# Labeler sums transposed by VectorE in 32x32 squares, and row block 0 loaded in three pieces, in a fused conditional-LoRA kernel

**Trace summary.** One profiled execution on the slowest core, in us unless ns is written; L12 is line 12 of the kernel. 1 busy time (PEld: TensorE's weight loads), 2 busy tenths in 40 slices (PEclk: granted clock), 3 DMA queues, 4 the chain that ended last, 5 costly groups with the idle time before them and its releaser, 6 DMA issues.

```text
span 72.6 us, 1064 instructions
## 1 busy us (share of the span) xinstructions
PE 69.3 (95%) x401; PEld 62.1 (86%) x401; DVE 41.1 (57%) x108; ACT 26.1 (36%) x64; POOL 0.8 (1%) x8
## 2 busy tenths in 40 slices
PE   5999999999999999999999999999999999999960
PEld 2389899999999999999998988888888887889940
DVE  0094489999999800199009999946159960303200
ACT  5270866995896233332253000005050000305020
POOL 4000000000000000000000000000000000000000
PEclk9999999999999999999999999999999999999999
DMA  0999999995000000000000000000009600000942
GB/s 7 315 330 311 399 311 311 360 409 160 0 0 0 0 0 0 0 9 9 0 0 0 0 0 0 0 0 0 0 0 337 236 15 0 0 0 0 353 152 72
DMA packets 3717, 7.43 MB, mean 102 GB/s; under 512 B 544, under 2 KB 800, under 8 KB 3712
## 3 DMA queue, kind: packets, MB, share of 16 engines
q1 hardware_dynamic: 3712, 7.37, 29.1%
HBM read 5.27 MB, written 2.10 MB: 101 GB/s over the span
## 4 chain that ended last, share of the span: by engine, by line
PE 95%; ACT 1%; issue 0%
PE ps L484 93%; PE ps L529 1%; PE ps L516 1%; ACT xy L301 1%
## 5 line engine op out<-in xcount | busy, mean ns | idle before, releaser
L484 PE MATMUL ps<-x_hi,mn_hi 128*128 128x512 f32 (+1 forms) x36 | 13.5, 375 | 0.0
L484 PE MATMUL ps<-x_hi,mn_lo 128*128 128x512 f32 (+1 forms) x36 | 13.2, 367 | 0.0
L484 PE MATMUL ps<-x_lo,mn_hi 128*128 128x512 f32 (+1 forms) x36 | 13.2, 366 | 0.0
L484 PE MATMUL ps<-mn_lo,x_hi 128*128 128x296 f32 x32 | 9.5, 298 | 0.0
L484 PE MATMUL ps<-mn_hi,x_lo 128*128 128x296 f32 x32 | 9.5, 298 | 0.0
L484 PE MATMUL ps<-mn_hi,x_hi 128*128 128x296 f32 x32 | 9.5, 298 | 0.0
L484 PE MATMUL ps<-r_hi,l_hi 128*128 128x288 f32 (+1 forms) x32 | 7.9, 340 | 0.0
L484 PEld LDWEIGHTS ps<-x_hi,mn_lo 128*128 128x128 f32 x36 | 6.8, 188 | 1.2
L484 PEld LDWEIGHTS ps<-x_lo,mn_hi 128*128 128x128 f32 x36 | 6.8, 189 | 1.0
L484 PEld LDWEIGHTS ps<-x_hi,mn_hi 128*128 128x128 f32 x36 | 6.8, 188 | 1.0
L484 PE MATMUL ps<-r_lo,l_hi 128*128 128x288 f32 (+1 forms) x32 | 7.6, 329 | 0.0
(11 more groups left out here) (77 smaller groups left out, 107.1 us busy)
## 6 DMA issues: line engine op xcount, KB each, us to landing
xy<-in_x SPq DMA_DIRECT2D x8, 256.0 KB, 4.9
out<-xy SPq DMA_DIRECT2D x7, 256.0 KB, 2.5
lr_raw<-in_lr SPq DMA_DIRECT2D x3, 592.0 KB, 5.8
lr_raw<-in_lr0r SPq DMA_DIRECT2D x1, 320.0 KB, 3.1
lr_raw<-in_lr0f SPq DMA_DIRECT2D x1, 272.0 KB, 2.8
aw_raw<-in_aw SPq DMA_DIRECT2D x1, 272.0 KB, 5.2
b_raw<-in_b SPq DMA_DIRECT2D x1, 256.0 KB, 3.5
out<-xy SPq DMA_DIRECT2D x2, 128.0 KB, 1.7
```

Source lines behind the costliest of these rows:

```text
L484: return nc.tensor.matmul(to, stationary, moving, start=start, stop=stop)
```

**Old kernel.**

- time, median of 3 (lowest to highest): 74.16 us (73.99 to 74.37)
- profiled execution, its own time: 74.36 us
- its span in the trace: 72.6 us, 1064 instructions
- PE busy: 69.3 us (95%), 401 matmuls
- PEld (weight loads, overlapping PE): 62.1 us (86%)
- DVE busy: 41.1 us (57%)
- ACT busy: 26.1 us (36%)
- chain that ended last: PE 95%, ACT 1%

**Reference program.**

```python
def _L0_cond_ref(x, language_ids, W, Wr, A, B):     # experts
    base = jnp.einsum('btd,od->bto', x, W)
    logits = jnp.einsum('btd,ed->bte', x, Wr) + one_hot(language_ids) * 5.0
    topw, topi = jax.lax.top_k(logits, 2)
    weights = jax.nn.softmax(topw, axis=-1)
    gates = jnp.sum(jax.nn.one_hot(topi, 8) * weights[..., None], axis=-2)
    h = jnp.einsum('btd,erd->bter', x, A)
    return base + 2.0 * jnp.einsum('bter,bte,eor->bto', h, gates, B)

def _L1_cond_ref(x, labeler_index, W, lora_A, lora_B_w):     # labelers
    base = jnp.einsum('bsi,oi->bso', x, W)
    low = jnp.einsum('bsi,bir->bsr', x, lora_A[labeler_index])
    return base + 0.5 * jnp.einsum('bsr,or->bso', low, lora_B_w)

x = x + _L0_cond_ref(x, itok_B_0_7, ...)
x = x + _L1_cond_ref(x, itok_B_0_2, ...)
```

**Patch.** The labelers' sums are no longer copied three times and transposed by TensorE. VectorE transposes them in squares of 32x32 straight into an SBUF tile `lowT_raw` (four instructions a chunk), ScalarE writes the high part twice, and VectorE the remainder once. Row block 0 comes in three pieces: the columns from 384 of its right factor with left block 2, then left blocks 3, 1 and 0, then the first 384 columns of the right factor. Row block 1 is issued once the first piece is in, block 2 once the third is, block 3 and `b0` once block 1 is, and `x` once block 2 is. The order of TensorE's matmuls of block 0, and of the splits that feed them, follows the pieces. One of the two short warm-up matmuls is dropped.

```diff
-    WARMUPS, SHORT_WARMUPS = 7, 2
-    assert D == 512 and N == 512 and ER == P and E == 8 and RW - CUT <= N
...
-        low_x3 = sb("low_x3", [P, TILES, 3, R1])
+        lowT_raw = sb("lowT_raw", [R1, CH, N])
...
-        NEAR = 2 * P
-        FAR = D - NEAR
...
+        piece_b, piece_l, piece_a = slice(CUT, RW + P), slice(RW + P, RW + D), slice(0, CUT)
+        l0_place = {2: 0, 3: 1, 1: 2, 0: 3}
...
+        def l0_raw(j):
+            return lr_raw[:, 0, RW + l0_place[j] * P:RW + (l0_place[j] + 1) * P]
...
-            sp.dma_start(lr_raw[:, 0, NEAR + CUT:], lr0f).then_inc(first_in, 16)
-            sp.dma_start(lr_raw[:, 0, 0:NEAR + CUT], lr0r).then_inc(rest_in, 16)
-
+            sp.dma_start(lr_raw[:, 0, piece_b], lr0b).then_inc(b_in, 16)
+            sp.dma_start(lr_raw[:, 0, piece_l], lr0l).then_inc(l_in, 16)
+            sp.dma_start(lr_raw[:, 0, piece_a], lr0a).then_inc(a_in, 16)
+
+            sp.wait_ge(b_in, 16)
             sp.dma_start(lr_raw[:, 1, :], lr[0]).then_inc(lr_in[1], 16)
-            sp.wait_ge(first_in, 16)
+            sp.wait_ge(a_in, 16)
             sp.dma_start(lr_raw[:, 2, :], lr[1]).then_inc(lr_in[2], 16)
-            sp.wait_ge(rest_in, 16)
+            sp.wait_ge(lr_in[1], 16)
             sp.dma_start(lr_raw[:, 3, :], lr[2]).then_inc(lr_in[3], 16)
-            sp.wait_ge(lr_in[1], 16)
             sp.dma_start(b0_raw[:, :, :], b0).then_inc(b0_in, 16)
+            sp.wait_ge(lr_in[2], 16)
...
-            act.wait_ge(first_in, 16)
-            for i, j in enumerate(far(0)):
-                hi(l_hi[:, 0, blk(j)], l0_far[:, blk(i)], l0_far_hi_ok)
-            act.wait_ge(rest_in, 16)
-            hi(l_hi[:, 0, blk(1)], l0_near[:, blk(1)], l0_near_hi_ok)
-            act.wait_ge(eye_ok, 1)
-            hi(l_hi[:, 0, blk(0)], l0_near[:, blk(0)], l0_near_hi_ok)
+            act.wait_ge(b_in, 16)
+            hi(l_hi[:, 0, blk(2)], l0_raw(2), l0_hi_ok[2])
+            act.wait_ge(l_in, 16)
+            hi(l_hi[:, 0, blk(3)], l0_raw(3), l0_hi_ok[3])
+            hi(l_hi[:, 0, blk(1)], l0_raw(1), l0_hi_ok[1])
+            act.wait_ge(l0_eye_ok, 1)
+            hi(l_hi[:, 0, blk(0)], l0_raw(0), l0_hi_ok[0])
+            act.wait_ge(r0_eye_ok, 1)
             hi(r_hi[:, 0, part_a], r_raw(0, part_a), r0_a_hi_ok)
             for k in range(1, K):
                 act.wait_ge(lr_in[k], 16)
                 hi(l_hi[:, k, pair(far(k))], l_raw(k, pair(far(k))), l_far_hi_ok)
-                act.wait_ge(eye_ok, k + 1)
+                act.wait_ge(eye_ok, k)
...
             def lowT_half(c):
-                act.wait_ge(lowT_done, c + 1)
-                hi(lowT[:, c, :], bank[4][0:3 * R1, :], lowT_hi_ok)
+                act.wait_ge(lowT_ok, (c + 1) * P // R1)
+                hi(lowT[0:R1, c, :], lowT_raw[:, c, :], lowT_hi_ok)
+                hi(lowT[R1:2 * R1, c, :], lowT_raw[:, c, :], lowT_hi_ok)
...
             def add_eye(k):
-                dve.wait_ge(lr_in[k] if k > 0 else rest_in, 16)
+                dve.wait_ge(lr_in[k], 16)
                 blocks = lr_raw[:, k, 0:(D + RW) // P * P].rearrange("p (b c) -> p b c", c=P)
-                both = blocks[:, 0:3:2, :] if k == 0 else blocks[:, k:k + K + 1:K, :]
+                both = blocks[:, k:k + K + 1:K, :]
                 dve.tensor_tensor(both, both, ident[:, :].unsqueeze(1).to_broadcast([P, 2, P]), ALU.add).then_inc(eye_ok, 1)
 
-            dve.wait_ge(first_in, 16)
+            def add_eye_0(block, ok):
+                dve.tensor_tensor(block, block, ident[:, :], ALU.add).then_inc(ok, 1)
+
+            def l0_lo(j):
+                dve.wait_ge(l0_hi_ok[j], 1)
+                lo(l_lo[:, 0, blk(j)], l0_raw(j), l_hi[:, 0, blk(j)], l0_lo_ok[j])
+
+            dve.wait_ge(b_in, 16)
             dve.tensor_copy(r_hi[:, 0, part_b], r_raw(0, part_b)).then_inc(r0_b_hi_ok, 1)
+            l0_lo(2)
             dve.wait_ge(r0_b_hi_ok, 1)
             lo(r_lo[:, 0, part_b], r_raw(0, part_b), r_hi[:, 0, part_b], r0_b_lo_ok)
             dve.wait_ge(ident_set, 2)
-            add_eye(0)
-            dve.wait_ge(l0_far_hi_ok, 2)
-            lo(l_lo[:, 0, pair(far(0))], l0_far, l_hi[:, 0, pair(far(0))], l0_lo_ok)
-            dve.wait_ge(l0_near_hi_ok, 2)
-            lo(l_lo[:, 0, pair(near(0))], l0_near, l_hi[:, 0, pair(near(0))], l0_lo_ok)
+            dve.wait_ge(l_in, 16)
+            add_eye_0(l0_raw(0), l0_eye_ok)
+            dve.wait_ge(a_in, 16)
+            add_eye_0(r_raw(0, slice(0, P)), r0_eye_ok)
+            for j in (3, 1, 0):
+                l0_lo(j)
...
                 dve.wait_ge(low_ok, c + 1)
-                dve.tensor_copy(low_x3[:, s, :, :], low[:, s, :].unsqueeze(2).to_broadcast([P, TPC, 3, R1])).then_inc(low_x3_ok, 1)
+                to = lowT_raw[:, c, :].rearrange("r (j q t) -> r j q t", j=TPC, t=R1)
+                for q in range(P // R1):
+                    dve.transpose(to[:, :, q, :], low[q * R1:(q + 1) * R1, s, :]).then_inc(lowT_ok, 1)
 
             def lowT_half(c):
-                dve.wait_ge(lowT_hi_ok, c + 1)
-                rows = slice(2 * R1, 3 * R1)
-                lo(lowT[rows, c, :], bank[4][rows, :], lowT[rows, c, :], lowT_lo_ok)
+                dve.wait_ge(lowT_hi_ok, 2 * c + 1)
+                lo(lowT[2 * R1:3 * R1, c, :], lowT_raw[:, c, :], lowT[0:R1, c, :], lowT_lo_ok)
...
-            def transpose_low(c):
-                pe.wait_ge(low_x3_ok, c + 1)
-                for i, t in enumerate(tiles(c)):
-                    last = nc.tensor.transpose(bank[4][0:3 * R1, blk(i)], low_x3[:, t, :, :].rearrange("p h r -> p (h r)"), ident[:, :])
-                last.then_inc(lowT_done, 1)
...
             pe.wait_ge(r0_b_hi_ok, 1)
-            for n, j in enumerate(far(0)):
-                pe.wait_ge(l0_far_hi_ok, n + 1)
+            pe.wait_ge(l0_hi_ok[2], 1)
+            high_high(part_b, b_bank(2), 2, 0, start=True)
+            pe.wait_ge(l0_lo_ok[2], 1)
+            low_high(part_b, b_bank(2), 2, 0)
+            for j in (3, 1):
+                pe.wait_ge(l0_hi_ok[j], 1)
                 high_high(part_b, b_bank(j), j, 0, start=True)
             pe.wait_ge(r0_b_lo_ok, 1)
-            for j in far(0):
+            for j in (2, 3, 1):
                 high_low(part_b, b_bank(j), j, 0)
-            for n, j in enumerate((1, 0)):
-                pe.wait_ge(l0_near_hi_ok, n + 1)
-                high_high(part_b, b_bank(j), j, 0, start=True)
-                high_low(part_b, b_bank(j), j, 0)
-            pe.wait_ge(l0_lo_ok, 1)
-            for j in far(0):
-                low_high(part_b, b_bank(j), j, 0)
+            pe.wait_ge(l0_hi_ok[0], 1)
+            high_high(part_b, b_bank(0), 0, 0, start=True)
+            high_low(part_b, b_bank(0), 0, 0)
             pe.wait_ge(r0_a_hi_ok, 1)
-            for j in range(K):
+            for j in (2, 3, 1, 0):
                 high_high(part_a, a_bank(j), j, 0, start=True)
-            for j in far(0):
-                low_high(part_a, a_bank(j), j, 0)
-            pe.wait_ge(l0_lo_ok, 2)
-            for j in near(0):
+            low_high(part_a, a_bank(2), 2, 0)
+            for j in (3, 1, 0):
+                pe.wait_ge(l0_lo_ok[j], 1)
                 low_high(part_b, b_bank(j), j, 0)
                 low_high(part_a, a_bank(j), j, 0)
             pe.wait_ge(r0_a_lo_ok, 1)
...
-            transpose_low(0)
+
+            pe.wait_ge(low_g_ok, TPC)
             transpose_hg(1)
             wide(3)
             experts_out(3)
             pe.wait_ge(b1_hi_ok, 1)
             pe.wait_ge(b1_lo_ok, 1)
-            pe.wait_ge(lowT_hi_ok, 1)
+            pe.wait_ge(lowT_hi_ok, 2)
...
             experts_out(K + 1)
-            transpose_low(1)
             pe.wait_ge(out_ok[2], 1)
             wide(K + 2)
             experts_out(K + 2)
-            pe.wait_ge(lowT_hi_ok, 2)
+            pe.wait_ge(lowT_hi_ok, 4)
...
+    blocks = [left[:, 0, j * P:(j + 1) * P] for j in (2, 3, 1, 0)]
     cut = d - P
     b1 = np.asarray(inputs["L1_cond_lora_B_w"]).T
     arrays = {
         "x": features_first(x.reshape(t, d)).reshape(P, k, 2, t // 2).transpose(2, 1, 0, 3),
         "ids": np.stack([per_token(inputs["itok_B_0_7"]), per_token(inputs["itok_B_0_2"])], 1),
-        "lr0f": np.concatenate([right[:, 0, cut:], left[:, 0, 2 * P:]], 1),
-        "lr0r": np.concatenate([left[:, 0, :2 * P], right[:, 0, :cut]], 1),
+        "lr0b": np.concatenate([right[:, 0, cut:], blocks[0]], 1),
+        "lr0l": np.concatenate(blocks[1:], 1),
+        "lr0a": right[:, 0, :cut],
```

More of the change, by code:

```diff
@@ L16, with build @@
 LABELER_SCALING = 16.0 / 32.0
-def build(nc, x, ids, lr0f, lr0r, lr, b0, aw, b1, out):
+def build(nc, x, ids, lr0b, lr0l, lr0a, lr, b0, aw, b1, out):
     CH, K, _, N = x.shape
@@ L49, in build @@
     HALF = N // 2
-    WARMUPS, SHORT_WARMUPS = 7, 2
-    assert D == 512 and N == 512 and ER == P and E == 8 and RW - CUT <= N
+    WARMUPS, SHORT_WARMUPS = 7, 1
+    assert D == 512 and N == 512 and ER == P and E == 8 and R1 == 32 and RW - CUT <= N
     with ExitStack() as ctx:
```

(18 more changed lines are left out.)

**Predicted.** The prediction took TensorE's instruction stream to bound the kernel from start to end (95% of the chain of waits). 74.16 us less 0.88 for the transposes and 0.1 for the head gave 73.2 us, range 72.7 to 73.9.

**Effect.** Faster: a run takes 0.63% less time than it did.

| | kernel before | changed kernel |
|---|---|---|
| time, median of 22 runs each (lowest to highest) | 74.16 us (73.87 to 74.68) | 74.06 us (72.95 to 75.27) |
| ratio to before | | 0.9937, 95% interval 0.991 to 0.9963 |
| profiled execution, its own time / span | 74.36 / 72.6 us | 74.87 / 73.1 us |
| PE busy | 69.3 us (95%), 401 matmuls | 68.6 us (94%), 392 matmuls |

The ratio leaves out runs over 1.5% above the kernel's fastest; the changed kernel's own runs spread wider than that, so it counts only the faster 11 of 22 (a gain of 0.47 us), and the medians of all runs, 0.10 us apart, are given beside it. Over all runs no gain is clear of the scatter (the means are 0.05 us apart), and the new kernel is scattered over 2.3 us where the old one kept within 0.8 us. The profiled execution is one of the longer ones and shows what a long run is made of.

What follows compares the result with a forecast made beforehand.

Steps and rivals of the forecast that it cites:

- The transposes: Two groups of four transposes of the labelers' sums, 0.44 us each, leave TensorE's chain: 0.88 us gained.
- The head: Kernel start: smaller first piece, block 1 landing at 7.2 to 7.6 us; gain 0.1 us, give or take 0.3.
- the strongest way to the other side: Loads: block 1 lands a microsecond later or block 3 is split too late; 1.3 us stalls, 74.5 us; slower 0.04.
- The warm-up and the earlier start: First piece 64 KB smaller: first real matmul 0.1 to 0.2 us earlier, one warm-up less making room.
- everything but a clear gain: Chances for the whole kernel's time: within 0.5% 0.10 and slower 0.04, against faster 0.86.

**Why the prediction was wrong.**

**The transposes: right.** The forecast took 0.88 us off for the eight transposes that TensorE no longer does. With the new transposes alone, on the old loads, the kernel took 73.45 us (four runs) against 74.31: 0.86 us. All of that work stood in an instruction stream that never waits, and what replaced it on VectorE and ScalarE took 2.7 us and was done 2.0 us before TensorE wanted it.

**The head: the step that failed.** The forecast gave the head (the first 20 us, up to TensorE's first matmul on `b_hi`, the high part of `b0`) a gain of 0.1 us, give or take 0.3. The changed kernel took 74.06 us, 0.10 less than before, where the transposes alone give 0.86: the head lost about 0.75 us on the median, where a gain of 0.1 was in the sum. With the change to the loads, to block 0 and to the warm-up alone, and the old transposes, the kernel took 74.90 us against 74.31, 0.59 us more on the medians (by the ratio of 1.0028, 0.9983 to 1.0074, that loss by itself is not certain). This is the main cause of the outcome: the new head hands back about seven eighths of what the transposes give, by the medians of all runs, and about half by the ratio (0.9937 is 0.47 us off 74.16). The change was forecast at 73.2 us and the range ended at 73.9, so even its upper end had no room for it.

Three things were wrong in that step.

- It sized block 1 alone, and there it was nearly right. Block 1 was expected at 7.2 to 7.6 us and landed at 7.75, TensorE reaching it 0.3 us later than before (9.05 us instead of 8.75). In the kernels where it landed at 8.03 and 8.08 us TensorE lost 0.6 us to it.
- Block 3 was named, as part of the strongest way to the other side, but as a matter of TensorE wanting it near 16 us. In the profiled run, one of the longer ones (74.87 us), it was issued at 7.77 us instead of 4.33 and landed at 13.90 instead of 10.36. TensorE then came 0.27 us later to its matmuls of block 3, on top of the 0.30 us at block 1, and lost more further on: VectorE works in order and stood 2.01 us for block 3, so block 2's last remainder and the remainders of `b0`, of four tiles of `x` and of `mn` all moved back with block 3's, from a landing that TensorE itself could nearly have borne. Between its first matmul of block 3 and the first on `b_hi` TensorE lost another 0.79 us (4.48 us where it was 3.69), most of it standing for `mn_lo`. So the first matmul on `b_hi` came at 21.27 us instead of 19.91: 1.36 us lost in the head, 0.83 gained behind, and a span 0.53 us longer. The landing that mattered was one before about 12 us, not 16: in the seven kernels traced with block 3 in by 12.0 us TensorE did not stand ahead of `b_hi`, in the three with 12.68, 13.05 and 13.90 us it stood 0.4 to 0.5 us.
- It treated a landing time as one number. Each transfer ends with the last of sixteen parts, and in the changed kernel fifteen parts of block 3 were in between 10.65 and 11.36 us, and the last came at 13.90. The later issue accounts for about 1.7 us of the landing (fifteen parts by 11.36 us instead of 9.64), the straggler for the rest. One packet of block 3 took 1.83 us where the median takes 0.18, most of the straggler's delay if it lies on the same one of the sixteen engines, which the trace does not tell. The kernel before has such packets too (up to 1.60 us), but its block 3 was in at 10.36 us, 1.2 us before VectorE took it up, and its last remainder was ready 2.0 us before TensorE's first matmul of the block, so that none of this reached TensorE there. Its runs lay within 0.8 us; those of the changed kernel, with that slack spent, lay within 2.3 us (72.95 to 75.27), the fastest of them below the forecast. That the slack is what makes this difference in all 22 runs is argued from the traces, one of each kernel, and not shown. The Trainium skill ("DMA: Bandwidth & Descriptors", section on why a DMA increments its semaphore by 16) says that a transfer runs on up to 16 engines that finish independently; the trace agrees, with parts of one transfer up to 3.25 us apart.

**What of the head costs what: open.** No single wait carries it. With block 3 issued early and the rest as changed the kernel took 74.13 us against 74.31 (four runs), and block 1 then landed at 8.08 us. With the old waits but three pieces it took 73.99 us against 74.31; the third piece, in flight together with block 1, came as late as 6.47 us in the one execution traced. Three kernels had the new transposes, but block 0's old order and both short warm-ups. With row block 0 in the two old loads and only block 1 issued late, the kernel took 73.94 us against 74.53, 0.27 us less of a gain than the transposes alone, with runs spread over 1.55 us. With all of the new waits it took 73.61 us against 74.53 (four runs): no loss at all. With the second of the two loads split into two transfers besides, it took 73.97 us against 74.11, and most of the gain was gone. So a third transfer ahead of block 1 may be what makes the late issue dear, but the two intervals overlap a little (0.9838 to 0.9935 without the split, 0.9923 to 1.0004 with it), and late blocks scattered the runs without it as well. The other way round, the changed kernel with the second and third piece in one transfer took 73.75 us against 74.11, better on the median (0.36 us under before, where the changed kernel is 0.10 under), but again with intervals that overlap. The new order of block 0's matmuls was never run by itself. Why single packets are slow is not shown either.

**The warm-up and the earlier start: right, and worth nothing here.** The first piece landed at 3.19 us instead of 3.55 and the first real matmul began at 3.78 us instead of 4.02, 0.24 us earlier where 0.1 to 0.2 was forecast; but TensorE then had to wait for block 1, so that this only lengthened the wait. With block 1 in at 6.98 us (second and third piece in one transfer) TensorE did reach it earlier, at 8.41 us instead of 8.75.

**The way to the other side was the right one, at too low a chance.** Late blocks that give the gain back were named, with 1.3 us of stalls and 74.5 us, and 0.14 was left for everything but a clear gain; about 0.75 us was lost on the median. A sum whose one term rests on when several transfers land, moved by 1.2 to 3.4 us at issue, deserved a range up to 74.5 and about even chances.

**What to carry to other kernels.**

Work taken off an engine that never waits came back nearly in full here (0.86 us of 0.88), and could be forecast from its rows. A load that is issued later must be followed through every engine that handles it in order, to the last thing that any of them makes behind it, and the slack that it lands with counts beside the usual time of landing: a wait ends with the last of sixteen parts, and one slow packet can take the slack away. With block 3 in at 10.4 us in the trace the kernel's runs lay within 0.8 us, with block 3 at 13.9 us within 2.3 us. Time the two halves of a change alone; here one gave 0.86 us, and the other lost most of it on the medians.

**What the runs showed of the hardware.**

- A later issue can land earlier. With row block 0 in two loads, block 1 issued at 1.65 us had its first part in at 5.49 us, eleven by 5.79 and its last at 7.42; issued at 3.47 us it had them all in between 6.38 and 6.71. Whoever needs the block waits for the last part.
- Single packets are slow, in every kernel. Of 384 packets of 4736 bytes the median took 0.18 us, and 9 to 21 took over 0.5 us; the longest of a trace took 0.85 to 1.83 us (1.60 in the kernel before, 1.83 in the changed one). Behind the part of block 3 that came 2.5 us after the other fifteen, the last part of each of the next four loads came 2.1 to 2.4 us after its fifteenth.
- While SyncE holds back an issue, the transfer engines run partly dry: a DMA share of 0.63 and 213 GB/s between 8 and 10 us in the changed kernel, against 1.02 and 372 GB/s in the kernel before.
- A stand of 1.89 us of TensorE at 5.5 to 7.4 us was followed by the granted clock at 0.50 between 8 and 10 us and 0.69 between 10 and 12; that execution took 76.12 us and one other 76.20, where the other nine of the same kernel took 73.62 to 74.67. A late piece of block 0 can so cost more than its own lateness.
- The square transpose of VectorE took 0.30 us for 32 partitions of 128 columns, and ScalarE's copy of 32 partitions of 512 columns 0.63 us, no less than its copy of 96 partitions from PSUM (0.59 us).
